# A fused FFN, attention, FFN kernel on eight cores: order of transposes, weight loads, x loads and token-shift mixes

**Profiler page.** How to read it: one execution, slowest core, us unless ns; L and a number is a source line. 1 busy time by engine, 2 the same in 40 slices (tenths; PEclk the granted TensorE clock), 3 DMA queues, 4 the chain that set the end, 5 groups by cost and what they waited for, 6 DMA issues and landing times.

```text
span 1473.4 us, 21448 instructions; the slowest of 8 cores (1446.1 to 1473.4 us)
## 1 busy us (share of the span) xinstructions
PE 1341.9 (91%) x6464; PEld 610.9 (41%) x6464; DVE 908.4 (62%) x1565; ACT 712.7 (48%) x1122; POOL 197.5 (13%) x374
## 2 busy tenths in 40 slices
PE   3999399999998999999999799999984899999996
PEld 2344134444443444444444344444432344444443
DVE  4743576777657857548157584837415877777665
ACT  5945465776433524315225152514406477667751
POOL 3103122221200100001001010100101212222000
PEclk9999699999999999999999899999996999999998
DMA  8939689767993242331321515140486466776651
GB/s 178 196 89 175 156 202 212 172 180 175 191 216 112 73 97 91 86 115 44 78 80 47 154 44 157 44 129 30 99 160 190 95 171 171 189 201 171 150 147 76
DMA packets 138545, 196.80 MB, mean 134 GB/s; under 512 B 98368, under 2 KB 98368, under 8 KB 137408
## 3 DMA queue, kind: packets, MB, share of 16 engines
q1 hardware_dynamic: 126768, 142.73, 33.9%
q0 software_dynamic: 11664, 52.70, 20.4%
HBM read 143.22 MB, written 50.33 MB: 131 GB/s over the span
## 4 chain that ended last, share of the span: by engine, by line
PE 57%; DVE 11%; DMA 9%; issue 8%; SPq 6%; ACT 6%; POOL 1%; DVEq 0%; ACTq 0%; POOLq 0%
PE ps L332 20%; PE ps L350 15%; PE ps L338 11%; SPq L557 6%; PE ps L482 5%; PE ps L466 4%; DMA RC<-x 4%; ACT RC L729 3%; DMA y1s<-RC 2%; DVE RB L895 2%; DVE RC L959 2%; ACT RC L734 2%; DVE bst L879 2%; PE ps L396 1%; DMA xp<-x 1%
## 5 line engine op out<-in xcount | busy, mean ns | idle before, releaser
L332 PE MATMUL ps<-RB,RW 128*128 128x512 bf16 x1280 | 282.1, 382 | 23.6 <-DVE RB L895 23.6
L338 PE MATMUL ps<-RW,RB 128*128 128x512 bf16 x1088 | 237.4, 379 | 14.9 <-DVE RB L895 14.8
L332 PE MATMUL ps<-xT,RW 128*128 128x512 bf16 x1152 | 249.6, 379 | 0.0
L350 PE MATMUL ps<-RW,RB 128*128 128x512 bf16 x816 | 184.7, 388 | 36.1 <-DVE RB L905 35.9
L332 PEld LDWEIGHTS ps<-RB,RW 128*128 128x128 bf16 x1280 | 126.1, 99 | 177.5 <-issue 28.8
L332 PEld LDWEIGHTS ps<-xT,RW 128*128 128x128 bf16 x1152 | 112.7, 98 | 135.9
L338 PEld LDWEIGHTS ps<-RW,RB 128*128 128x128 bf16 x1088 | 105.5, 98 | 146.5 <-issue 21.4
L786 ACT ACTIVATE RC<-ps,cder 128x512 f32<-128x512 f32 x64 | 44.0, 687 | 249.4 <-PE ps L332 249.4
L895 DVE SCALAR_TENSOR_TENSOR RB<-xT,cols_s,RC 128x512 bf16<-128x512 bf16 x128 | 93.7, 748 | 112.0 <-ACT RC L729 112.0
L635 POOL TENSOR_SCALAR vare<-mv 128x1 f32<-128x1 f32 x96 | 32.7, 340 | 835.5 <-DVE mv L881 834.9
L350 PEld LDWEIGHTS ps<-RW,RB 128*128 128x128 bf16 x816 | 80.6, 99 | 138.5 <-issue 47.0
(11 more groups left out here) (92 smaller groups left out, 1405.4 us busy)
## 6 DMA issues: line engine op xcount, KB each, us to landing
xr<-y1s SPq DMA_DIRECT2D x32, 512.0 KB, 4.9
y2s<-xr SPq DMA_DIRECT2D x32, 512.0 KB, 3.6
RC<-x POOLq DMA_DIRECT2D x28, 512.0 KB, 11.3
y1s<-RC SPq DMA_DIRECT2D x28, 512.0 KB, 8.4
xp<-y1s SPq DMA_DIRECT2D x28, 512.0 KB, 3.6
RC<-y2s POOLq DMA_DIRECT2D x28, 512.0 KB, 9.9
y<-RC SPq DMA_DIRECT2D x28, 512.0 KB, 7.0
xp<-y2s SPq DMA_DIRECT2D x23, 512.0 KB, 5.1
```

The source lines that it names most:

```text
L332: op = t.matmul(out=ps[:], lhsT=w(cc), rhs=act(cc), start=(cc == 0), stop=(cc == 7))
L338: op = t.matmul(out=ps[:], lhsT=act(cc)[:, b * 128:(b + 1) * 128], rhs=rhs(cc, h), start=(cc == 0), stop=(cc == 7))
L350: op = t.matmul(out=ps[:], lhsT=lhs(cc), rhs=w_7[:, slot, cc, :], start=(first and cc == 0), stop=(last and cc == 3), skip_group_check=True)
```

**Starting point.**

| | before |
|---|---|
| median of 3 runs | 1474.5 us (1472.39 to 1480.61) |
| profiled execution, own time | 1475.01 us |
| its span, slowest core (0) | 1473.4 us |
| spans of the 8 cores | 1446.1 to 1473.4 us |
| TensorE matmul busy | 1341.9 us (91%) |
| VectorE, ScalarE, GpSimd busy | 908.4 (62%), 712.7 (48%), 197.5 us (13%) |
| chain that ended last | PE 57%, DVE 11%, DMA 9%, issue 8%, SyncE's queue 6%, ACT 6% |

**Task.**

```python
def _L0_ffn_ref(x, W_r, W_k, W_v, mu_r, mu_k):
    x_prev = jnp.concatenate([jnp.zeros((B, 1, C), x.dtype), x[:, :-1, :]], axis=1)
    xr = mu_r * x + (1.0 - mu_r) * x_prev
    xk = mu_k * x + (1.0 - mu_k) * x_prev
    r = jax.nn.sigmoid(jnp.einsum('btc,dc->btd', xr, W_r))
    k = jnp.einsum('btc,dc->btd', xk, W_k)
    k_act = jnp.square(jax.nn.relu(k))
    return r * jnp.einsum('btc,dc->btd', k_act, W_v)

def _L0_attn_ref(x, qkv_w, qkv_b, gate_w, gate_b, ln_g, ln_b):
    xn = _layer_norm(x, ln_g, ln_b)
    q, k, v = jnp.split(xn @ qkv_w + qkv_b, 3, axis=-1)
    gate = jax.nn.sigmoid(xn @ gate_w + gate_b)
    k = k * gate
    q = jax.nn.elu(q) + 1.0
    k = jax.nn.elu(k) + 1.0
    attn = jnp.einsum('btd,bsd->bts', q, k) * mask
    out_num = jnp.einsum('bts,bsd->btd', attn, v)
    out_den = jnp.sum(q * jnp.cumsum(k, axis=1), axis=-1, keepdims=True) + DEN_EPS
    return out_num / out_den

x = x + 0.5 * _L0_ffn_ref(_layernorm(x), ...)
x = x + _L0_attn_ref(_layernorm(x), ...)
x = x + 0.5 * _L0_ffn_ref(_layernorm(x), ...)
```

**Change tried.**

- Start: SyncE issues the transposes of tiles 2 and 3 before the stores of tiles 0 and 1. GpSimd computes the rstd of tile 3 before it issues the residuals of tile 0. VectorE takes the statistics of tile 3, and ScalarE its normalisations, before the k mixes of tile 2.
- x loads from the fifteenth block on are issued by ScalarE, one normalisation behind the one that frees the buffer, and no longer by SyncE.
- Attention has a fourth x buffer (`xpD`, in room that `rl32` and the end of `aT` use), so the fourth block's statistics come in the Q loop and its normalisation ahead of the QK copies.
- At position 15 `w_fk` is issued behind the K matmuls but ahead of the rstd of tile 16; `w_fr` and `w_fv` are issued only when tile 16's transposes have landed and V is through. At position 16 the held-back x loads are issued before tile 17's transposes.
- Four of the eight r mixes (two before) of the next FFN tile are made ahead of its position, two of them finished by VectorE as well. Positions 2 and 16 keep two.

```diff
@@ -71,6 +71,19 @@
         return ()
     n = p + 1 if is_attn(p) else p + 2
     return (n,) if n < NPOS else ()
+def r_ahead(p):
+    return 1 if p in (2, 2 * NT) else 2
+def slots_of(n):
+    if n < NT + 2 or n > 2 * NT + 1:
+        return range(6)
+    return (0, 1, 2, 6) if n <= 2 * NT else range(3)
 
 
 def xt_no(n):
@@ -208,6 +221,7 @@
     th_ = RC[:, 0:8192].bitcast(F32).rearrange("p (s t) -> p s t", s=8)
     xpC = RC[:, 8192:10240].bitcast(F32)
     rl32 = RC[:, 10240:12288].bitcast(F32).rearrange("p (s t) -> p s t", s=2)
+    xpD = RC[:, 10240:12288].bitcast(F32)
     ring = RC[:, 12288:18432].bitcast(F32).rearrange("p (s t) -> p s t", s=6)
     u32, esum, tmp = ring[:, 0:2], ring[:, 2:4], ring[:, 4:6]
     ath, akg, ae = ring[:, 0:2], ring[:, 2:4], ring[:, 4:6]
@@ -215,7 +229,7 @@
     aT = RC[:, 4096:12288].rearrange("p (j t) -> p j t", j=16)
     xsum = RC[:, 4096:9216].rearrange("p (s c t) -> p s c t", s=5, c=4)
     xTb = (xT0, xT1)
-    xp = [b[:] for b in xp3] + [xpA, xpB, xpC]
+    xp = [b[:] for b in xp3] + [xpA, xpB, xpC, xpD]
 
     def xkT(n):
         return xkT1 if n == 1 else xkT_
@@ -238,7 +252,7 @@
     d_fr = [S(f"d_fr{i}") for i in range(2)]
     d_fv = [S(f"d_fv{i}") for i in range(4)]
     d_w = {n: S("d2_" + n) for n in WN}
-    d_xp = [S(f"d_xp{i}") for i in range(6)]
+    d_xp = [S(f"d_xp{i}") for i in range(7)]
     d_xr = [S(f"d_xr{i}") for i in range(NXR)]
     d_st = [S(f"d_st{i}") for i in range(NXR)]
     d_acc = [S(f"d_acc{b}") for b in range(4)]
@@ -267,10 +281,10 @@
     carry_no = {n: i + 1 for i, n in enumerate(n for n in range(NPOS) if not is_attn(n))}
 
     slot_of, slot_use, slot_before = [], [], []
-    last_q, count = [-1] * 6, [0] * 6
+    last_q, count = [-1] * 7, [0] * 7
     for q in range(4 * NPOS):
         n = q // 4
-        s = min(range(6 if n < NT + 2 or n >= 18 else 3), key=lambda i: last_q[i])
+        s = min(slots_of(n), key=lambda i: last_q[i])
         slot_of.append(s)
         slot_before.append(last_q[s])
         count[s] += 1
@@ -532,12 +546,15 @@
             sy.dma_start(out=xp[slot_of[q]], in_=source(p)[rows(p, b), :]).then_inc(d_xp[slot_of[q]], 16)
 
     def late(q):
-        return q >= 72 and 0 <= slot_before[q] < 40
-
-    def loads_behind(sy, n):
-        for q in range(4 * NPOS):
-            if slot_before[q] >= 0 and slot_before[q] // 4 == n and q != 4 * 17 + 3 and not late(q):
-                load_xp(sy, q)
+        return (q >= 72 and 0 <= slot_before[q] < 40) or (q // 4 == 13 and slot_of[q] == 6)
+    def load_behind(s, q):
+        if q in slot_before:
+            f = slot_before.index(q)
+            if f >= 14 and not late(f):
+                load_xp(s, f)
 
     def xt_free(sy, n):
         m = max(m for m in range(n) if xt_no(m) == xt_no(n))
@@ -590,34 +607,35 @@
         sy.wait_ge(d_fv[2], 16)
         for q in range(8, 14):
             load_xp(sy, q)
-        for p in range(NPOS):
+        for n in (2, 3):
+            dma_transposes(sy, n)
+        stores_ffn(sy, 0)
+        stores_ffn(sy, 1)
+        for p in range(2, NPOS):
             if p == 2 * NT:
-                dma_transposes(sy, 17)
+                banks.wait(sy, ("AV", p - 1, 7))
                 for q in range(72, 4 * NPOS):
                     if late(q):
                         load_xp(sy, q)
+                dma_transposes(sy, 17)
             if p == NT - 1:
                 stores_ffn(sy, p)
                 load_xr(sy, 0)
                 load_xr(sy, 1)
                 sy.wait_ge(d_w["w_v"], 16)
+                sy.wait_ge(act_ka, 8 * NT)
+                load_xp(sy, slot_of.index(6))
             for n in stats_tiles(p)[:1]:
-                if is_attn(p):
-                    loads_behind(sy, n)
-                    dma_transposes(sy, n)
-                else:
-                    dma_transposes(sy, n)
-                    loads_behind(sy, n)
-            if p == 2 * NT - 1:
-                load_xp(sy, 4 * 17 + 3)
+                dma_transposes(sy, n)
             if p == NPOS - 2:
                 load_last(sy)
             if is_attn(p):
                 stores_attn(sy, p)
             elif p not in (NT - 1, NPOS - 1):
                 stores_ffn(sy, p)
-            if p == 2 * NT - 1:
-                loads_behind(sy, 17)
+            if p == 11:
+                banks.wait(sy, ("AV", p, 7))
+                load_xp(sy, slot_of.index(6, 52))
         stores_last(sy)
         for s in range(NXR):
             sy.wait_ge(d_st[s], 16 * len(range(s, 4 * NT, NXR)))
@@ -670,7 +688,11 @@
         for i in (0, 2, 1, 3):
             g.dma_start(out=RW[:, 24576 + 2048 * i:24576 + 2048 * (i + 1)],
                         in_=W["w_fv"][:, 2048 * i:2048 * (i + 1)]).then_inc(d_fv[i], 16)
-        for p in range(NPOS):
+        pool_rstd(g, 2)
+        pool_rstd(g, 3)
+        pool_residual(g, 0)
+        pool_residual(g, 1)
+        for p in range(2, NPOS):
             if 3 <= p <= 6:
                 i = p - 3
                 if i == 0:
@@ -678,6 +700,9 @@
                     g.dma_start(out=brep[:], in_=BVR).then_inc(d_brep, 16)
                 g.dma_start(out=RW[:, 16384 + 2048 * i:16384 + 2048 * (i + 1)],
                             in_=W["w_g"][:, 2048 * i:2048 * (i + 1)]).then_inc(d_w["w_g"], 16)
+            if p == 2 * NT - 1:
+                banks.wait(g, ("K", p, 7))
+                pool_weights(g, "w_fk", 0)
             for n in stats_tiles(p)[:1]:
                 pool_rstd(g, n)
             if p == NT - 1:
@@ -685,16 +710,17 @@
                 pool_weights(g, "w_k", 0)
                 banks.wait(g, ("R", p, 7))
                 pool_weights(g, "w_q", 8192)
-            if p == 2 * NT - 1:
-                banks.wait(g, ("K", p, 7))
-                pool_weights(g, "w_fk", 0)
-                banks.wait(g, ("Q", p, 7))
-                pool_weights(g, "w_fr", 8192)
             if not is_attn(p) and p < NPOS - 1:
                 pool_residual(g, p)
-            if p in (NT - 1, 2 * NT - 1):
+            if p == NT - 1:
                 banks.wait(g, last_v(p))
-                pool_weights(g, "w_v" if p == NT - 1 else "w_fv", 24576)
+                pool_weights(g, "w_v", 24576)
+            if p == 2 * NT - 1:
+                banks.wait(g, ("Q", p, 7))
+                banks.wait(g, last_v(p))
+                xt_there(g, 2 * NT)
+                pool_weights(g, "w_fr", 8192)
+                pool_weights(g, "w_fv", 24576)
             for n in stats_tiles(p)[1:]:
                 pool_rstd(g, n)
 
@@ -717,6 +743,10 @@
         e = q % 8
         s.activation(out=xn[:, b, :], in_=xp[slot_of[q]], func=AF.Identity, scale=rstd[:, e:e + 1],
                      bias=nmr[:, e:e + 1]).then_inc(s_norm, 1)
+        if b:
+            load_behind(s, q - 1)
+        if b == 3:
+            load_behind(s, q)
 
     def act_mix(s, n, kind, i):
         m = mix_no[n, kind, i]
@@ -758,20 +788,23 @@
         stats = [(m, b) for m in stats_tiles(p) for b in range(4)]
         for jc in range(8):
             act_k_out(s, p, jc)
-            if jc < 6:
-                act_mix(s, p, "r", jc + 2)
+            if jc + 2 * r_ahead(p) < 8:
+                act_mix(s, p, "r", jc + 2 * r_ahead(p))
         for g in range(8):
             act_r_out(s, p, g)
             if mixes:
                 act_mix(s, n, "k", g)
-        for i in range(4):
-            if stats:
-                act_norm(s, *stats[i])
-            if i < 2 and seven(p):
-                act_esum(s, p, i)
         if mixes:
             act_mix(s, n, "r", 0)
             act_mix(s, n, "r", 1)
+        for i in range(4):
+            if i < 2 and seven(p):
+                act_esum(s, p, i)
+            if stats:
+                act_norm(s, *stats[i])
+        if mixes:
+            act_mix(s, n, "r", 2)
+            act_mix(s, n, "r", 3)
 
     def act_attn(s, p):
         a, n = p - NT, p + 1
@@ -807,11 +840,9 @@
         if seven(p):
             act_esum(s, p, 0)
             act_esum(s, p, 1)
-        if stats:
-            act_norm(s, *stats[2])
+        for m, b in stats[2:]:
+            act_norm(s, m, b)
         for j in list(range(4 * ti, 4 * ti + 4)) + list(range(4 * ti)):
-            if j == 4 * ti + 3 and stats:
-                act_norm(s, *stats[3])
             ps = banks.wait(s, ("QK", p, j))
             lo = max(0, j - 4 * ti) * 128
             op = s.copy(out=aT[:, j, lo:TT], in_=ps[:, lo:TT])
@@ -857,10 +888,10 @@
         for h in range(2):
             for b in range(4):
                 act_r_out(s, 1, 2 * b + h)
+        for b in range(4):
+            act_norm(s, 3, b)
         for i in range(8):
             act_mix(s, 2, "k", i)
-        for b in range(4):
-            act_norm(s, 3, b)
         act_mix(s, 2, "r", 0)
         act_mix(s, 2, "r", 1)
         for p in range(2, NPOS):
@@ -969,9 +1000,9 @@
         mixes = n < NPOS and not is_attn(n)
         stats = [(m, b) for m in stats_tiles(p) for b in range(4)]
```

(20 more changed lines are left out.)

**Forecast.** The prediction took TensorE to bound the kernel, with gains only where it pauses: 18 + 21 + 8 + 9 = 56 us off 1474.5 us gives about 1418 us, range 1396 to 1446.

**Effect.** Run time went up by 5.0%.

The kernel became slower: 1554.5 us (median of 4 runs, 1544.7 to 1751.1) against 1477.6 us, ratio 1.0505 with a 95% interval of 1.0389 to 1.0622. In some executions the cores of one die ran at a lower clock and took longer, so the ratios, and every time given from here on unless it is called a median of all runs, leave these executions out: 1550.4 us after against 1474.5 us before. The profiled execution took 1544.68 us.

What follows compares the result with a forecast made beforehand.

Steps and rivals of the forecast that it cites:

- The sum: Gains expected from shortening four kinds of TensorE pause: 18 + 21 + 8 + 9 = 56 us.
- ScalarE's queue would hold loads up: Strongest way to slower: x loads held behind waits, weights late for TensorE, near 1485 us; slower had chance 0.03.
- The DMA limit: Engines 98% busy from 110 to 175 us: 18 us return as store waits, late weights cost some, about 1445 us.
- The start: Wait of 24.8 us before position 2's V: tile 3's transposes ahead of tile 0's stores should save 18 us.
- The transition: Pause of 23.6 us before the second FFN's first K: w_fr and w_fv behind tile 16's transpose should save 21 us.
- attention: Fourth block's late statistics delay transposes and VectorE's outputs, 11.2 us in all; a fourth buffer should save 8 us.
- The early r mixes: TensorE's waits for r mixes, 14.8 us in 13 waits; making half of the mixes early should save 9 us.

**Why the prediction was wrong.**

The prediction was 1418 us, with a range of 1396 to 1446; measured were 1554.5 us (median of all runs).

The main cause is the x loads that ScalarE issues right behind its normalisations, beside the DMA transposes of the same tile. With these loads given back to SyncE, behind the transposes, and the rest of the change kept, the kernel took 1416.3 us, ratio 0.9634 (0.9585 to 0.9682); with them it takes 1550.4 us, ratio 1.0505. So this part costs 134 us, more than twice the 54 us that the rest gains (1470.6 - 1416.3).

1. **The sum had no term for the moved loads.** That was the step that failed. The prediction put the move of the x loads to ScalarE at nothing: it took it as a change of the issuing engine, and named as its danger only that ScalarE's queue would hold loads up (1485 us). What moved was when they run. Before, SyncE's program order kept three things apart: transposes, 7.33 us a tile; then loads; then, by chance of the schedule, GpSimd's residuals. After, the loads go out 1.8 to 5.7 us after the first transpose, the transposes take up to 32.64 us, the residual that meets them takes 33.78 us (14.30 before), and the store behind it delays the next tile's R outputs and with them the sums for V. TensorE's waits for those sums grew from 35.9 to 140.1 us. With ScalarE still issuing, but only once the transposes had landed, the kernel took 1438.0 us (0.9772): the overlap is the main loss, and the queue with its later loads at most the 22 us that remain. The sign had stood in the profile of the kernel before: there too transposes beside other traffic took up to 9.19 us each, and one beside weight loads 28.14 us. The prediction counted these as pauses to remove and didn't ask where the change would make new ones.

2. **The DMA limit had the right place and the wrong cause and size.** The prediction took the 98% busy share of one stretch as the sign of traffic that would bind: the 18 us of the start would then come back as waits for stores in positions 3 to 5, and the time would be 1445 us. The pauses did come through residuals and stores, in positions 3 to 7, but they cost the first FFN 92 us on the slowest core, and the loads' new place made them, not the traffic as such. The bytes didn't change (196.80 MB on both pages), and from 205 to 350 us the rate fell from 181 to 110 GB/s while the DMA share rose from 0.73 to 0.88. What grew was the time of a small packet, from 33 to 92 ns. The busy share is no measure of what is left: where transposes, loads and residuals ran together the shares of their queues added up to 113.5%, so 98% doesn't mean that 2% were free. The question that would have found it is which transfers share the engines after the change, and which of them are made of small packets.

3. **The start: 18 us forecast, 17 us measured** on the slowest cores (V of position 2 starts at 156.7 instead of 173.6 us; by the mean of the eight cores 156.6 instead of 170.4, so 14 us). This step held: tile 3's transposes no longer stand behind the stores of tile 0.

4. **The transition, 21 us, and attention, 8 us: 37 us measured for both.** The wait of 23.6 us before the first K of the second FFN fell to 3.7 us, the waits of attention's outputs from 11.2 to 2.5 us. These two waits make 29 of the 37 us; the rest is not assigned, and no run takes the weights' order and the fourth x buffer apart. The weights behind the transposes did here what was expected of them, and it is the same mechanism as point 1 with the other sign: transposes that shared the engines with weight loads took 42 us at this place before the change, and 5 us after.

5. **The early r mixes: 9 us forecast, nothing measured on the whole.** TensorE's waits ahead of R fell from 14.8 us to 1.2, as forecast. But with the loads on SyncE, four mixes early gave 1416.3 us and two 1411.9 us, with intervals that overlap. In the second FFN the early mixes gave 8.5 us (339.3 against 347.8 us, mean of eight cores), near what was priced for the whole; at the start and in the first FFN they cost 11 us. There waits came back ahead of V (over the whole span 21.0 against 7.9 us on the slowest cores), probably since normalisations and transposes start later behind the mixes: in position 3 the transposes began 4.6 us into V, and 2.4 us with two mixes early. Why the second FFN is spared, no run shows. The error was to count a wait that is removed as time that is gained. Beside the early loads the same mixes even cost 53 us (1550.4 against 1497.7 us without them).

6. **That the kernel with the loads back on SyncE took 1416.3 us, near the forecast of 1418, is in part chance.** By the mean of the eight cores the start gained 17 us (18 priced) and attention with the transition 36 us (29 priced), while the second FFN gained 12 us and the first lost 6 us where the mixes were to give 9.

What was shown: the loads beside the transposes are the cause (undone alone, 134 us back; done alone to the kernel before, 38 us lost; delayed on the same queue, 112 us back). What GpSimd issues takes part in it: with the residuals, and the pieces of w_g behind them, held until the transposes had landed, the kernel took 1485.2 us, 65 us back. What is only argued: that the early mixes worsen it because they leave 4.4 instead of 5.1 to 5.5 us between the last normalisation and the first residual. That fits the numbers but no run changed this gap alone. What stays open: why the first FFN lost more than the second (73 against 28 us by the mean of the eight cores). GpSimd loads w_g, a weight of attention, only in positions 3 to 6, beside the slow transposes, and no run moved these loads alone.

The pauses cost more than their length: the V that follows one began at a lower granted clock. In position 3 its first 44 matmuls took 12.24 us behind the pause of 11.2 us (11.32 us in the kernel before, behind one of 2.3), and 9.51 us in position 7 of the kernel before, where there was no pause; the granted clock was 0.79 over these 12.3 us and 1.00 over the undisturbed V, so of TensorE's two levels, 2.4 and 1.2 GHz, the lower one served a part of it. Over the span TensorE was busy for 8.6 us more with the same 6464 matmuls.

**What to carry to other kernels.**

A queue in program order is also a schedule: before moving a transfer to another engine's queue, list what it ran behind, and what it will run beside. Keep large plain loads and accumulating DMAs out of the few microseconds in which DMA transposes feed the critical path; if another engine must issue them, let it wait for the transposes. And count a removed wait as gained only after asking which wait stands next for the same engine in the same tile.

**What the runs showed of the hardware.**

- From the first issue to the end of the last, a tile's four transposes took 5.6 to 7.6 us in positions 2 to 6 of the slowest core with the x loads behind them, 8.8 to 19.2 us with four 512 KB loads beside them and the accumulating DMAs held back, and 10.1 to 32.6 us with both beside them. A single one took 22.86 us.
- A transpose packet of 250 bytes went from 33 to 92 ns in such company; a 3.6 KB packet of ScalarE's loads took 200 ns in attention (from 550 to 700 us: 1152 packets, 9.6% of 16 engines' time) and 293 ns here. Of these two kinds the small packets lost more, 2.8 times against 1.5.
- A second queue gave no bandwidth here: from 205 to 350 us the rate fell from 181 to 110 GB/s. The Trainium skill, page "DMA: Bandwidth & Descriptors", section "Issuing engines are not separate DMA queues", says that DMAs of different issuing engines run on the same 16 DMA engines and that a second issuer saves issue time only. The trace agrees, and it adds the price of sharing, about 25 us on one tile's transposes (32.64 against 7.33 us).
- The collision is not the same on all cores of one execution: with the loads alone moved to ScalarE the cores took 1446.0 to 1512.1 us, with the loads on SyncE and all else of the change 1395.8 to 1410.7 us. A wide spread between cores that do the same work went here with transfers that race each other.
